# A two-layer graph network on one core: layer two's first eight groups gather from a table without the last two tiles, four padding gathers are left out, and ScalarE takes the first roots

**Profiler page.** One profiled execution on the slowest core, in us unless ns is written; L12 is line 12 of the kernel. 1 busy time (PEld: TensorE's weight loads), 2 busy tenths in 40 slices (PEclk: granted clock), 3 DMA queues, 4 the chain that ended last, 5 costly groups with the idle time before them and its releaser, 6 DMA issues.

```text
span 2110.8 us, 42174 instructions
## 1 busy us (share of the span) xinstructions
PE 1732.7 (82%) x10678; PEld 1570.2 (74%) x10679; DVE 1000.9 (47%) x4061; ACT 430.7 (20%) x861; POOL 1540.7 (73%) x1630
## 2 busy tenths in 40 slices
PE   5898888888888888888858888888878878888787
PEld 2797788788877887888747777777767767777676
DVE  5676667667667666666732222222222222223232
ACT  3322232232232232232211111111111111111110
POOL 5677777777777777777647777777777777777774
PEclk9997555555555555555557667766767777766775
DMA  3222222222222222222122222222222222222221
GB/s 74 39 43 43 43 41 43 42 42 43 43 43 42 43 42 42 43 43 41 35 39 44 45 43 45 43 44 45 45 43 45 44 45 46 43 43 46 43 46 21
DMA packets 410384, 91.14 MB, mean 43 GB/s; under 512 B 373500, under 2 KB 384385, under 8 KB 410342
## 3 DMA queue, kind: packets, MB, share of 16 engines
q0 software_dynamic: 51712, 53.06, 13.1%
q1 hardware_dynamic: 347816, 34.20, 12.0%
q10 hardware_dynamic: 10814, 3.41, 0.7%
HBM read 86.43 MB, written 4.04 MB: 43 GB/s over the span
## 4 chain that ended last, share of the span: by engine, by line
POOL 53%; issue 23%; PE 13%; DVE 6%; DMA 3%; DVEq 0%; POOLq 0%; SPq 0%; ACT 0%; ACTq 0%
POOL z L455 53%; PE banks L667 3%; PE banks L689 3%; PE banks L657 2%; DMA z<-source_rows,idx 2%; DMA tgt<-in_dst_dram 1%; PE banks L1506 1%; PE banks L674 1%; PE banks L679 1%; PE banks L488 1%; DVE folded L873 0%; DVE SM L865 0%; DVE tile_deviation L516 0%; DVE kept L910 0%; SPq L423 0%
## 5 line engine op out<-in xcount | busy, mean ns | idle before, releaser
L455 POOL DMA_INDIRECT z<-source_rows,idx x1616 | 1532.4, 948 | 544.9 <-issue 481.8
L1192 DVE COPY zT<-banks 128x512 f32<-128x512 f32 x202 | 139.8, 692 | 728.9 <-PE banks L1083 618.1
L667 PEld LDWEIGHTS banks<-queryT,zT 97*128 97x128 f32 x1616 | 425.8, 327 | 4.6 <-issue 3.4
L1083 PE MATMUL banks<-ident,z 128*128 128x128 f32 x808 | 263.3, 377 | 189.7 <-DMA z<-source_rows,idx 143.3
L667 PE MATMUL banks<-queryT,zT 97*128 x1616 | 416.2, 361 | 2.8 <-issue 2.8
L657 PE MATMUL banks<-ident,z 128*128 128x128 f32 x808 | 295.6, 418 | 74.0 <-DMA z<-source_rows,idx 70.7
L1083 PEld LDWEIGHTS banks<-ident,z 128*128 128x128 f32 x808 | 179.5, 242 | 215.5 <-issue 153.0
L1110 PEld LDWEIGHTS banks<-z,hid 128*128 128x128 f32 x1616 | 311.3, 268 | 20.7 <-ACT hid L1153 2.8
L1110 PE MATMUL banks<-z,hid 128*128 128x32 f32 x1616 | 324.6, 314 | 1.4 <-ACT hid L1153 0.3
L1092 PE MATMUL banks<-Wg,zT 128*128 128x128 f32 x1616 | 323.9, 363 | 0.0
L1153 ACT ACTIVATE hid<-banks 128x512 f32<-128x512 f32 x202 | 120.6, 597 | 898.7 <-PE banks L1092 867.8
(11 more groups left out here) (174 smaller groups left out, 1543.1 us busy)
## 6 DMA issues: line engine op xcount, KB each, us to landing
z<-in_edge_attr_dram SPq DMA_DIRECT2D x404, 64.0 KB, 2.3
z<-source_rows,idx POOLq DMA_INDIRECT x1616, 2.4
idx<-in_src_dram SPq DMA_DIRECT2D x404, 2.0 KB
tgt<-in_dst_dram SPq DMA_DIRECT2D x404, 2.0 KB
Wg<-target_rows SPq DMA_DIRECT2D x202, 16.0 KB
target_rows<-tile_targets ACTq DMA_DIRECT2D x25, 62.5 KB
source_rows<-X ACTq DMA_DIRECT2D x24, 31.2 KB
out_dram<-tile_out ACTq DMA_DIRECT2D x24, 31.2 KB
```

Of the source, the lines that this page charges most:

```text
L455: nc.gpsimd.indirect_dma_start(z[:, s, j, 0:D], None, table[:, :], bass.IndirectOffsetOnAxis(ap=idx[:, s, j:j + 1].bitcast(U32), axis=0)). ...
L667: last = nc.tensor.matmul(p_s[:, :, 0, j, :], zT[0:ZF, off % 2, j * P:(j + 1) * P], queryT[0:ZF, :, bass.ds(base, W)], start=True, stop=True)
L1083: last = nc.tensor.transpose(p_zt[:, off % 2, j * P:(j + 1) * P], z[:, s, j, :], ident[:, :])
L1192: nc.vector.tensor_copy(zT[:, off % 2, :], p_zt[:, off % 2, :]).then_inc(s_ztc2, 1)
```

**Timings so far.**

| what | us |
|---|---|
| time, median of 3 runs (2106.19 to 2112.01) | 2111.43 |
| the profiled execution's own time | 2112.66 |
| its span in the trace | 2110.8 |
| busy: GpSimd / TensorE / VectorE / ScalarE | 1540.7 / 1732.7 / 1000.9 / 430.7 |
| GpSimd, gathers, 1616 of 948 ns | 1532.4 |
| mean granted TensorE clock (1 is 2.4 GHz) | 0.658 |

**Computes.**

```python
# layer one
h = _layernorm(x, ln1_g, ln1_b)
q, k, v = h @ Wq + bq, h @ Wk + bk, h @ Wv + bv        # two heads of 64
kj, vj = k[src] + edge_attr @ We, v[src] + edge_attr @ We
alpha = sum(q[tgt] * kj) / 8
a = segment_softmax(alpha, tgt)
out = segment_sum(a * vj, tgt) @ Wp + bp + x
y = gelu(_layernorm(out, ln2_g, ln2_b) @ W1 + b1) @ W2 + b2 + out
x = layernorm(x + y)
# layer two
msg = relu(concat(x[src], x[dst], edge_attr) @ mW1 + mb1) @ mW2 + mb2
agg = segment_sum(msg, dst)
x = layernorm(x + relu(concat(x, agg) @ uW1 + ub1) @ uW2 + ub2)
```

**Change tried.** Three things. **The early table.** Each of the tiles 0 to 22 is stored into a second table as well; its last two tiles are zero. Layer two's first eight groups gather from it as soon as it is there, and the missing rows' share of the hidden product is added by TensorE: for each chunk two more products, of a 0/1 matrix (VectorE compares the group's source numbers, spread over the partitions, with the tile's node numbers) with the tile's nodes times the source weights. Layer two takes the ring's slots where layer one stopped, from slot 2 on. **Padding.** The last group holds 213 real edges, so it needs two chunks of gathers and not four, in each layer. **Roots.** The first layer norm's square root is ScalarE's Sqrt; VectorE did it by a guess and two Newton steps. The last step of each TensorE loop is also written out, since its counts differ. Cut to its core:

```diff
+LATE = 2
+EARLY_T = NT - LATE
+LAST_J = -(-(EDGES - (G - 1) * GE) // P)
...
+def slot2(off):
+    return (off + G) % RING
...
+def chunks_of(it, off):
+    return LAST_J if isinstance(it, int) and at(it, off) == G - 1 else J
...
+        sources_row = queryT.rearrange("p h n -> p (h n)")[:, 0:RING * GE].bitcast(I32).rearrange(
+            "p (g p2 j) -> p g j p2", g=RING, j=J)
+        is_late = best.rearrange("p h n -> p (h n)")[:, 0:2 * LATE * GE].rearrange("p (b t e) -> p b t e", b=2, t=LATE)
...
             link(dve, nc.vector.tensor_reduce(sums, scratch, AX.X, ALU.add))
-            link(dve, nc.vector.tensor_scalar(sums, sums, 1.0 / D / 16, EPS / 16, ALU.mult, ALU.add))
-            root, part_root = stat[0:TN, 3, part], stat[0:TN, 4, part]
...
-            link(dve, nc.vector.reciprocal(scale, root))
+            nc.vector.tensor_scalar(sums, sums, 1.0 / D, EPS, ALU.mult, ALU.add).then_inc(s_var, 1)
+
+        def deviation(act, turn, part):
+            act.wait_ge(s_var, turn)
+            nc.scalar.activation(stat[0:TN, 3, part], stat[0:TN, 1, part], ACT.Sqrt).then_inc(s_std, 1)
...
+        def rescale(dve, b, turn, part):
...
+            dve.wait_ge(s_std, turn)
+            link(dve, nc.vector.reciprocal(stat[0:TN, 2, part], stat[0:TN, 3, part]))
...
-            for j in range(J):
+            for j in range(chunks_of(it, off)):
                 nc.gpsimd.indirect_dma_start(
...
-        def store_tile(act, t):
+        def store_tile(act, t, early):
             act.wait_ge(s_nxs, t + 1)
             act.dma_start(source_rows2[bass.ds(t * TN, TN), :], tile_columns(X1, t)).then_inc(s_xo, 16)
+            if early:
+                act.dma_start(early_rows[bass.ds(t * TN, TN), :], tile_columns(X1, t)).then_inc(s_early, 16)
...
                     sp.wait_ge(s_agg, G - (G - 1 - off) % RING)
                 load_edges2(sp, 0, off, False)
+            if first:
+                sp.wait_ge(s_sc, G)
+                for k in range(RING):
+                    sp.dma_start(queryT.rearrange("p h n -> p (h n)")[:, k * GE:(k + 1) * GE].bitcast(I32),
+                                 spread(src[k * GE:(k + 1) * GE])).then_inc(s_late_src, 16)
             sp.wait_ge(s_base2, 2)
...
+            pool.wait_ge(s_early, 16 * (EARLY_T + 1))
+            for off in range(RING):
+                gather(0, off, early_rows)
+            pool.wait_ge(s_xo, 16 * LAST_T)
+            pool.wait_ge(s_xo24, 32)
+            later_groups(nc.gpsimd, gather)
...
+                if late:
+                    pe.wait_ge(s_is_late, at(it, off) + 1)
                 for j in range(J):
...
+                    for t in range(LATE if late else 0):
+                        last = nc.tensor.matmul(p_pre[:, off % 2, j * HID:(j + 1) * HID],
+                                                is_late[0:TN, off % 2, t, j * P:(j + 1) * P], late_msg[0:TN, t, :],
+                                                start=False, stop=t == LATE - 1)
...
                 pe.wait_ge(s_c, 32 * RING)
+                pe.wait_ge(s_nrc, NT + 1)
+                for t in range(LATE):
+                    last = nc.tensor.matmul(p_late[:, t, :], nodesT[0:D, (EARLY_T + t) * TN:(EARLY_T + t + 1) * TN],
+                                            Wg[0:D, 0, :], start=True, stop=True)
+                last.then_inc(s_late_p, 1)
...
+            def mark_late(g):
+                dve.wait_ge(s_late_src, 16 * RING)
+                for t in range(LATE):
+                    last = nc.vector.tensor_scalar(is_late[:, g % 2, t, :].rearrange("p (j n) -> p j n", j=J),
+                                                   sources_row[:, g, :, :], late_id[:, t:t + 1], None, ALU.is_equal)
+                last.then_inc(s_is_late, 1)
...
                 center(dve, X, H, T, A)
-                rescale(H, A).then_inc(s_h, 1)
...
                 center(dve, X, H, T, B)
-                rescale(H, B).then_inc(s_h, 1)
+                rescale(dve, H, 1, A).then_inc(s_h, 1)
+                rescale(dve, H, 2, B).then_inc(s_h, 1)
```

More of the change, by code:

```diff
@@ L39 @@
 EP = G * GE
+LAST_J = -(-(EDGES - (G - 1) * GE) // P)
+assert J % LAST_J == 0
 W = 32
@@ L90, in build @@
         source_rows2 = nc.dram_tensor("source_rows2", (NODES, D), F32).ap()
+        early_rows = nc.dram_tensor("early_rows", (NODES, D), F32).ap()
         target_rows = nc.dram_tensor("target_rows", (NP, HID), F32).ap()
@@ L99, in build @@
         HT = sb("HT", [P, NP])
-        stat = sb("stat", [P, 5, NT])
+        stat = sb("stat", [P, 4, NT])
         rows = sb("rows", [P, 2, D])
@@ L112, in build @@
         msgT = sb("msgT", [P, NP])
+        late_id = sb("late_id", [P, LATE])
+        late_msg = sb("late_messages", [P, LATE, HID])
         base0 = sb("base0", [1, 2, G])
@@ L211, in build @@
         s_h = sem("normalized_ready")
+        s_var = sem("variance_ready")
+        s_std = sem("deviation_ready")
         s_tp = sem("transposed")
@@ L233, in build @@
         s_out = sem("last_output_rows_written")
+        s_late_src = sem("late_sources_in")
+        s_late_id = sem("late_nodes_numbered")
+        s_late_p = sem("late_products")
+        s_late_m = sem("late_products_copied")
+        s_is_late = sem("late_sources_marked")
         s_gath1 = [sem(f"gathered_{i}") for i in range(RING)]
@@ L280, in build @@
         s_ro = sem("target_rows_out")
+        s_early = sem("early_rows_out")
         node_sems1 = [s_na, s_no, s_nd, s_ni, s_nh, s_nt, s_nc, s_n1, s_ng, s_n2, s_nx, s_nxs, s_nxt, s_nxc, s_nr, s_nrc, s_xo,
-                      s_ro]
+                      s_ro, s_early]
         s_base2 = sem("bases_ready_again")
@@ L331, in center @@
             a, b, scratch = by_tile(a, part), by_tile(b, part), by_tile(scratch, part)
-            mean, sums, scale = (stat[0:TN, k, part] for k in range(3))
+            mean, sums = (stat[0:TN, k, part] for k in range(2))
             link(dve, nc.vector.tensor_reduce(mean, a, AX.X, ALU.add))
@@ L337, in center @@
             link(dve, nc.vector.tensor_reduce(sums, scratch, AX.X, ALU.add))
-            link(dve, nc.vector.tensor_scalar(sums, sums, 1.0 / D / 16, EPS / 16, ALU.mult, ALU.add))
-            root, part_root = stat[0:TN, 3, part], stat[0:TN, 4, part]
[L340 to L346, removed]
-            link(dve, nc.vector.reciprocal(scale, root))
-        def rescale(b, part):
+            nc.vector.tensor_scalar(sums, sums, 1.0 / D, EPS, ALU.mult, ALU.add).then_inc(s_var, 1)
[3 more added lines that the diff above has]
+        def rescale(dve, b, turn, part):
             shape = [TN, part.stop - part.start, D]
+            dve.wait_ge(s_std, turn)
+            link(dve, nc.vector.reciprocal(stat[0:TN, 2, part], stat[0:TN, 3, part]))
             b = by_tile(b, part)
@@ L383, in build, with ends @@
         ea_g = ea.rearrange("(g p j) d -> g p j d", p=P, j=J)
+        src_last, dst_last = (v[(G - 1) * GE:EP].rearrange("(h p j) -> p h j", p=P, j=LAST_J) for v in (src, dst))
+        ea_last = ea[(G - 1) * GE:(G - 1) * GE + LAST_J * P, :].rearrange("(p j) d -> p j d", p=P)
+        def ends(it, off):
+            if chunks_of(it, off) < J:
+                return src_last, dst_last, ea_last
+            g = bass.ds(at(it, off), 1)
+            return (src_g[g, :, :].rearrange("g p j -> p g j"), dst_g[g, :, :].rearrange("g p j -> p g j"),
+                    ea_g[g, :, :, :].rearrange("g p j d -> p (g j) d"))
         def bases_of(eng, of, g, n):
@@ L421, in load_edges1 @@
                 sp.wait_ge(s_agg, at(it, off) - RING + 1)
[L422 to L426, removed]
+            sources, targets, features = ends(it, off)
@@ L428, in load_edges2 @@
+            cols = dict(j=chunks_of(it, off))
+            sp.dma_start(idx[:, s, :].rearrange("p (h j) -> p h j", **cols), sources).then_inc(s_ends1[s], 16)
+            sp.dma_start(tgt[:, s, :].rearrange("p (h j) -> p h j", **cols), targets).then_inc(s_ends1[s], 16)
+            sp.dma_start(z[:, s, 0:chunks_of(it, off), D:D + ED], features).then_inc(s_ea1[s], 16)
         def load_edges2(sp, it, off, wait):
-            s = slot(off)
+            s = slot2(off)
             if wait:
                 sp.wait_ge(s_agg2, at(it, off) - RING + 1)
-            g = at(it, off)
@@ L439, in load_window @@
+            sp.dma_start(idx[:, s, :].rearrange("p (h j) -> p h j", **cols), sources).then_inc(s_ends2[s], 16)
+            sp.dma_start(tgt[:, s, :].rearrange("p (h j) -> p h j", **cols), targets).then_inc(s_ends2[s], 16)
+            sp.dma_start(z[:, s, 0:chunks_of(it, off), D:D + ED], features).then_inc(s_ea2[s], 16)
         def load_window(sp, off, base):
-            s = slot(off)
+            s = slot2(off)
             sp.dma_start(Wg[D + ED:P, s, :], target_rows[bass.ds(base, W), :]).then_inc(s_win[s], 16)
@@ L444, in gathered, with gather_group @@
         def gathered(r, it, off):
-            a_round = STEPS + (1 if slot(off) < G - STEPS * RING else 0)
```

(89 more changed lines are left out.)

**Outcome.** New time over old: 0.9889, so faster.

The changed kernel took 2086.43 us (median of 4, 2084.65 to 2086.97), the kernel before 2108.81 us beside it (4 runs, 2105.94 to 2112.01): ratio 0.9889, 95% interval 0.9878 to 0.9901, so 22.4 us or 1.1% faster. The profiled execution took 2086.2 us, its span is 2084.4 us.

What follows compares the result with a forecast made beforehand. GpSimd's stream of 1616 gathers, 1.25 us each, was taken to bound the kernel. Start 3.3, seam 15, padding 2 and 2, less 1.5 given back, made about 21 us less: 2090.5 us, range 2083 to 2101.

Steps and rivals of the forecast that it cites:

- The seam between the layers: Between the layers: with the early table only index and target loads hold the gathers; restart near 1061, 15 us earlier.
- The start: First layer norm: roots moved to ScalarE let TensorE's first score products and the stream's first stop come 3 to 3.5 us earlier.
- Padding, 2 + 2 us forecast: Ends of both layers: two dropped gathers ahead of the seam bring about 2 us, the two at the end about 2.
- the two dropped gathers ahead of the seam bring about 2 us: End of layer one: dropping two gathers was to bring about 2 us of their 2.5.
- Given back by the extra products: Behind the seam: extra products make TensorE trail and slots come free late; 0 to 4 us lost, 1.5 in the sum.
- The forecast's strongest way to slower: Behind the seam: with the backlog TensorE's clock stays at half, it never catches up; near 2135 us, chance of slower 0.03.

**Why the prediction was right.**

The forecast was about 21 us less, 2090.5 us in a range of 2083 to 2101, and 2086.43 us were measured. The mechanism holds: GpSimd's row gathers form one stream, 1.25 us each, and the kernel's end moves with that stream's stops and its number of gathers. **The main cause is the early table: with it alone undone the kernel took 2099.35 us, 12.9 us more than the changed kernel and over half of the 22.4 us gained.** The stream's end (the end of the last gather, in one profiled execution of each kernel) nearly adds up:

| undone in the changed kernel | stream's end, us | later by |
|---|---|---|
| nothing | 2065.23 | |
| early table | 2078.49 | 13.26 |
| roots (table load kept early) | 2070.51 | 5.28 |
| four padding gathers | 2068.07 | 2.84 |
| all (the kernel before) | 2086.85 | 21.62 |

13.26 + 5.28 + 2.84 = 21.38 of 21.62 us. That it closes so well is partly luck. Single executions differ by 1 to 2 us in layer one: some 774 gathers there took 947 ns on average in some traces and 950 in the one with the roots undone, of whose 5.28 us only 3.87 stand at the stream's first stop. And the 1.15 us that ScalarE's earlier function-table load brought was undone in none of the three. Term by term:

- **The seam between the layers, 15 us forecast: right, 14.61 at the restart.** Before, the stream waited there for the last tile's rows. The step was that with the early table only the loads of layer two's first indices and targets, issued near the sum of layer one's last group but one, would hold it. The first gather of layer two moved from 1076.28 to 1055.34, and with the table alone undone back to 1069.95. When these loads waited only until their own slots were free, the stream restarted at 1043.50, then held by the table's own last rows, and the kernel took 2079.36 us: the old wait kept 7.1 us away.
- **The start, 3 to 3.5 us forecast: undersized.** The stream's first stop, at a full ring, ended 5.02 us earlier (68.35 for 73.37). The roots gave 3.87. The forecast had named what covers each root (VectorE centers the second half beside the one and rescales the first half beside the other), but counted less than its own rows hold: the two root chains on VectorE took 2.23 and 2.28 us, and the second half's rescale came 3.81 us earlier (17.24 for 21.05). The other 1.15 are a side effect that the forecast missed: ScalarE's table load of 1.28 us ran at 25.75 ahead of the first copy of turned nodes, on the path, and a Sqrt as its first function puts it at 3.27. With the roots back on VectorE and the load kept early, the first stop ended at 72.22.
- **Padding, 2 + 2 us forecast: oversized in layer one.** Two gathers of rows that hold no edge were dropped at the end of each layer. The stop at the seam ends with a sum and the loads behind it, not with the last gather, so gathers ahead of it only shorten the stop: with all four back it took 15.24 us for 18.16, and the restart was the same (1055.04 for 1055.34). The step "the two dropped gathers ahead of the seam bring about 2 us" is wrong for the stream: back in layer one alone, they moved its end by 0.47 us, and those of layer two by 2.22. The times do not settle it (2090.82 us with layer one's back, 2089.15 with layer two's), because of the last stretch, told below.
- **Given back by the extra products, 1.5 us forecast: right by size, wrong by reason.** The forecast feared that TensorE would start hardly before 1085 us and free the ring's slots late. It started at 1079.72, and behind the restart the stream made no stop. TensorE then had gathered groups waiting for it, and with this backlog the granted clock rose from 0.50 (1075 to 1085 us) to 0.98 and 1.00 (1085 to 1125). A group with its extra products took 4.66 us (from 1086.98 to 1091.64), less than the stream's 5.0. Yet the eight extra products are dear: their 16 passes hold TensorE for 3.4 us at the low clock (four times 0.85, as from 1080.28 to 1081.13) and for 1.8 at full, where the forecast assumed 2 at the low clock. The first two rows are at the low clock, the others at full:

```profile
1080.28 1.06 PE L1157 MATMUL banks<-late_messages,best 125*128 125x128 f32 x4
1081.13 0.64 PE L1153 MATMUL banks<-Wg,zT 128*128 128x128 f32 x2
...
1086.98 0.47 PE L1153 MATMUL banks<-Wg,zT 128*128 128x128 f32 x2
1087.29 0.61 PE L1157 MATMUL banks<-late_messages,best 125*128 125x128 f32 x4
1087.73 0.39 PE L1153 MATMUL banks<-Wg,zT 128*128 128x128 f32 x2
...
1091.64 0.47 PE L1153 MATMUL banks<-Wg,zT 128*128 128x128 f32 x2
```

  What was given back instead, 1.35 us of stream, goes with slower gathers: the 47 behind the restart took 964 and 1019 ns instead of 947, 1.6 us in all.
- **The forecast's strongest way to slower**, TensorE staying at half clock behind the extra products, did not come: it caught up by 1145 us.

So the nearness of the sum is luck in part: 1.7 us too little at the start and 1.3 too much for padding nearly cancelled, and the 1.5 given back came another way.

What stays open is the last stretch, from the last gather to the span's end. By the granted clock in it, one profiled execution each:

| kernel | stretch, us | clock |
|---|---|---|
| before | 23.95 | 0.56 |
| changed | 19.17 | 0.86 |
| changed, without the table | 19.91 | 0.84 |
| changed, roots back on VectorE | 19.59 | 0.85 |
| changed, layer two's first loads waiting for their own slots | 21.45 | 0.74 |
| changed, padding back in both layers | 23.63 | 0.57 |
| changed, padding back in layer one | 26.80 | 0.50 |
| changed, padding back in layer two | 19.05 | 0.83 |

The time goes with the clock and not with the padding. The medians with the padding back (both layers, layer one, layer two) are 5.5, 4.4 and 2.7 us above the changed kernel, where the stream's end moved by 2.84, 0.47 and 2.22; the rest may lie in this stretch, but only one execution of each was traced. And the 26.4 us between the profiled spans before and after hold 4.8 of this stretch (23.95 less 19.17), of which no run tells whether the change has a part in them. What sets the clock there, no run tells.

**What to carry to other kernels.**

Where one queue paces a kernel, count its stops, and for each stop name what ends it: dropping work ahead of a stop that something else ends buys nothing, and a second wait may stand ready behind the one that is removed (here the table's own rows, then the full ring). Account for a change by when the pacing stream ends, stop by stop: here that told terms of 2 to 5 us apart, while the medians mixed them with an end stretch that varied by up to 7.8 us (19.05 to 26.80). And when a buffer ring is renumbered, renumber the waits too: the old wait was still correct and cost 7.1 us.

**What was not expected of the hardware.**

**ScalarE's first function costs its table load where it stands.** The load took 1.28 us in every trace, and a copy alone brings it on (25.75 to 27.04 us before). The Trainium skill, "ScalarE: Activation LUTs", section "What ACT_TABLE_LOAD costs", gives about 1283 ns for the load and about 1380 ns of drain for every switch to a different set. The load agrees; no drain showed. At this first load the copy began at the load's end, and so did the next function at a later switch in the changed kernel, where a copy ends at 378.34 us, the load runs from 378.35 to 379.63 and the next activation starts at 379.64.

**Some gathers beside VectorE's marks are slower.** A mark is the 0/1 matrix that VectorE makes for a group's missing rows. From the timelines of VectorE and GpSimd in the changed kernel:

```profile
1101.38 1.27 DVE L1276 TENSOR_SCALAR best<-queryT,late_id 128x512 f32<-128x512 int32 x2
...
1110.69 1.28 DVE L1276 TENSOR_SCALAR best<-queryT,late_id 128x512 f32<-128x512 int32 x2
```

```profile
1101.05 1.14 POOL L490 DMA_INDIRECT z<-source_rows,idx  x1 [0.31 <-issue]
1102.49 1.20 POOL L490 DMA_INDIRECT z<-source_rows,idx  x1 [0.30 <-issue]
1103.99 0.95 POOL L490 DMA_INDIRECT z<-source_rows,idx  x1 [0.30 <-issue]
...
1110.35 1.14 POOL L490 DMA_INDIRECT z<-source_rows,idx  x1 [0.30 <-issue]
1111.80 1.19 POOL L490 DMA_INDIRECT z<-source_rows,idx  x1 [0.30 <-issue]
```

Of the 15 gathers that overlap a mark in this trace nine took 0.99 to 1.20 us and six 0.94 or 0.95; of the 40 others between 1050 and 1125 us one took 1.04 and the rest at most 0.95. The Trainium skill, "SBUF — State Buffer", section "SBUF: two separate sides", says that GpSimd cannot write a transfer's descriptors while VectorE runs an operation in a two-port mode. The rows fit that only in part, since six gathers beside marks were as short as the rest, and no row tells whether a mark is such an operation. No run took the marks away and left the rest, so the reason is open; the lengthening, 1.6 us in all, is measured.
